# Expert token weights spread over the partitions by DMA from SBUF rows, and the second routed multiplication on GpSimd

## The chip, the cores and the metric

The kernel runs on one NeuronCore of a Trainium2 chip as one launch. The metric is device time in microseconds (us). The engines are TensorE (PE, with its weight loads shown as PEld), VectorE (DVE), ScalarE (ACT), GpSimd (POOL) and SyncE (SP, which only issues DMAs here). Each engine runs its own list of instructions in order and waits on semaphores. Data lies in SBUF (128 partitions) and in the eight PSUM banks, which TensorE writes.

## The reference

A vision-language block of two layers on 16 x 64 tokens of 128 features: cross attention and a convolutional FFN in layer 0, cross attention and a mixture of experts in layer 1, each after a layer norm and added to x with a tanh gate. The part that the change touches is the last one:

```python
def _L1_ffn_ref(x, gate_w, w1, w2, w3, sw1, sw2, sw3, expert_bias):   # 8 experts, top 2, DIM = HID = 128
    xf = x.reshape(-1, dim)
    scores = jax.nn.sigmoid(xf @ gate_w.T)
    _, sel = jax.lax.top_k(scores + expert_bias[None, :], 2)
    ...
    routed = xf[tok_idx] * scores_sorted[:, None]
    for e in range(8):
        h = jax.nn.silu(routed @ w1[e].T) * (routed @ w3[e].T)
        out_r = out_r + jnp.where(m, h @ w2[e].T, 0)
    shared = jax.nn.silu(xf @ sw1.T) * (xf @ sw3.T) @ sw2.T
    out = shared.at[tok_idx].add(out_r * scores_sorted[:, None])
```

Before it, in the same order: `x + tanh(g) * cross_attention(...)`, `x + tanh(g) * ffn(...)`, `x + tanh(g) * cross_attention_16_heads(...)`.

## The kernel before

The 1024 tokens are eight tiles of 128, in two groups of four tiles (512 tokens). The program is cut into steps such as `G.0.3` (step G, group 0, expert 3). Four tables at the top of the file (PE, ACT, DVE, POOL) list the steps of each engine in the order in which it runs them, and PE_BANKS gives the PSUM bank of each TensorE step. Nothing is scheduled while it runs: a step that waits holds up every step behind it on its engine. SP has no table; its DMAs stand in program order in the `sync` block.

The mixture of experts goes like this for a group g. The normed x is transposed (`xT3`), TensorE forms the gate's scores (`gate`), ScalarE a tanh (`gsig`), and VectorE works out which two experts each token goes to (`router`, L841 to L852); its result `cw` holds, per token (partition) and expert (column), the token's weight, zero for an expert that is not chosen. No token is gathered: every expert runs on all 512 tokens, multiplied by their weights. For that the weight of a token has to stand in all 128 partitions of a tile whose columns are tokens. Before the change this is done by products: `router` splits `cw` into three bf16 terms (L855 to L858), `cwT` transposes them (L1098), `cwT_out` copies them to SBUF (L626), and for each expert `cwb` multiplies by the 0/1 matrix `sel`, a bf16 product of 24 x 128 by 24 x 512 that leaves the weights of 512 tokens in all partitions of a PSUM bank. Then VectorE makes `xs = xT3 * weights` (L873) and `xs2 = xs * weights` (L874); TensorE makes `G = w1 xs` and `U = w3 xs2`, each one 128x512 fp32 product that the trace shows as two matmul rows; ScalarE makes silu(G) (L638), VectorE multiplies it by U (`hid`, L884), and TensorE adds the product with w2 to two accumulating banks (`f1`, `f1b`). Expert 0 is the shared one and takes xT3 itself. `xs` and `xs2` have three buffers each. `out` (L892) closes a pair of tiles and SP stores it (L368). kT1, the keys of layer 1's attention, are read last by the steps `S1`.

Of the kernel before, what the change touches and what calls it, by code (L numbers as in the profile page):

```python
# [6 lines left out]
    kT1.1.0 v1.1.0 v1.3.1 s2b.1 xT1.0 qT1.0.5 qT1.0.0 qT1.0.2 f0.1 qT1.0.6 qT1.0.7 qT1.0.1 qT1.0.4 qT1.0.3 xT1.1 S1.1
    qT1.1.7 qT1.1.2 S1.0 qT1.1.4 qT1.1.3 qT1.1.5 qT1.1.6 S1.2 P1T.2 qT1.1.1 P1T.0 qT1.1.0 S1.3 S1.4 P1T.3 S1.5 P1T.1
    pv1.1 pv1.0 P1T.6 y1.1 P1T.7 y1.0 pv1.3 P1T.4 S1.6 P1T.5 y1.3 P1T.11 pv1.2 P1T.8 S1.7 P1T.9 P1T.10 y1.2 pv1.5
    P1T.12 pv1.4 y1.5 P1T.13 P1T.14 y1.4 xT3.0 P1T.15 pv1.6 gate.0 pv1.7 y1.6 y1.7 cwT.0 U.0.0 cwb.0.1 cwb.0.5 cwb.0.3  # L10
    cwb.0.6 cwb.0.4 G.0.0 U.0.1 G.0.1 G.0.3 U.0.3 xT3.1 cwb.0.2 f1.0.0 G.0.4 gate.1 G.0.2 U.0.4 U.0.6 U.0.2 G.1.0
    G.0.6 f1.0.1 cwT.1 cwb.0.8 f1.0.2 G.0.5 U.0.5 cwb.1.2 f1.0.3 cwb.1.4 cwb.1.1 cwb.0.7 f1.0.4 G.0.8 U.0.8 G.0.7
    U.1.1 U.0.7 G.1.1 f1.0.5 G.1.2 f1.0.6 U.1.4 f1.0.7 U.1.2 f1.0.8 cwb.1.8 cwb.1.6 f1b.0 U.1.0 G.1.4 cwb.1.5 f1.1.0
    cwb.1.3 cwb.1.7 f1.1.1 G.1.5 U.1.5 G.1.3 f1.1.2 U.1.3 G.1.8 U.1.7 f1.1.3 G.1.6 f1.1.4 U.1.6 f1.1.5 G.1.7 f1.1.6
    U.1.8 f1.1.7 f1.1.8 f1b.1
"""
ACT = """
    kT1_out.0.1 kT1_out.0.2 kT1_out.0.5 kT1_out.0.4 kT1_out.0.0 gates kT1_out.0.3 kT1_out.0.7 kT1_out.0.6 kT1_out.1.7
    kT1_out.1.1 v1_out.3.0 lnT_out.0 v1_out.6.1 v1_out.2.1 cnT_out.0 kT1_out.1.6 sq.3 sq.2 sq.0 sq.1 lnT_out.1
    cnT_out.1 v1_out.5.1 kT1_out.1.2 sq.4 sq.5 qkT0_out.2 sq.7 qkT0_out.3 qkT0_out.1 qkT0_out.0 sq.6 v0_out.2  # L20
    qkT0_out.4 exp0.0 qkT0_out.5 exp0.1 qkT0_out.6 qkT0_out.7 v0_out.1 P0T_out.0 kT1_out.1.4 v0_out.0 P0T_out.1 exp0.2
    oT0_out.0.0 oT0_out.0.1 exp0.3 v1_out.0.0 P0T_out.2 v0_out.3 kT1_out.1.5 v1_out.1.1 kT1_out.1.3 v1_out.7.1 ln1.0
# [1149 lines left out]
```

## Time and profile before

| | us |
|---|---|
| median of 3 runs | 199.94 (199.81 to 200.73) |
| profiled execution, its own time | 200.57 |
| its span, first to last instruction | 198.8 |
| TensorE busy | 190.4, 96% of the span |
| VectorE, ScalarE, GpSimd busy | 141.6, 110.5, 64.0 |
| granted TensorE clock | full |

The span is what lies between the first and the last instruction; 200.57 less 198.8 lies around it. Busy shares tell which engine is full, the chain of waits tells which work set the end, and a stretch by stretch view tells where they differ. The DMA figures give packets (one contiguous run each) and the time that these took as a share of what 16 DMA engines have.

### The profile page before, as it was taken

The numbers are of one execution on the slowest core, as the hardware profiler recorded it, in microseconds if no ns is written. First come the engines' busy times: TensorE is split into PE (matmuls) and PEld (weight loads), VectorE is DVE, ScalarE is ACT, GpSimd is POOL, SyncE is SP. The second block draws the span as 40 slices with busy tenths as digits, with TensorE's granted clock in tenths as the row PEclk, the third lists the DMA queues.
The fourth block names the chain that finished last, engine by engine and source line by source line (L and its number), as shares of the span: only waits on it lengthen the run. The fifth ranks groups of instructions, "written<-read, shape, count | busy, mean of one in ns | idle before, by whom it ended". The sixth has DMA issues, their size and how long they took to land.

```text
span 198.8 us, 5182 instructions
## 1 busy us (share of the span) xinstructions
PE 190.4 (96%) x2112; PEld 126.0 (63%) x2112; DVE 141.6 (71%) x352; ACT 110.5 (56%) x225; POOL 64.0 (32%) x78
## 2 busy tenths in 40 slices
PE   7999999998999999899999999999999999999993
PEld 4435788763645555436578999989555654756663
DVE  1598567842658798765899999875799775669523
ACT  2577887898689555554967778754342222212110
POOL 7877696355061054050334355630200000000000
PEclk9999999999999999999999999999999999999999
DMA  5991000000040000700000000000000000010001
GB/s 176 342 335 70 3 2 0 5 3 0 0 119 3 0 0 0 241 0 5 0 3 7 5 3 3 3 3 0 3 2 0 0 3 0 0 53 0 3 0 53
DMA packets 3657, 7.20 MB, mean 36 GB/s; under 512 B 369, under 2 KB 1874, under 8 KB 3634
## 3 DMA queue, kind: packets, MB, share of 16 engines
q1 hardware_dynamic: 2912, 5.82, 8.9%
q10 hardware_dynamic: 722, 1.06, 1.6%
q8 instruction: 17, 0.28, 0.6%
q14 instruction: 6, 0.05, 0.1%
HBM read 6.35 MB, written 0.52 MB: 35 GB/s over the span
## 4 chain that ended last, share of the span: by engine, by line
PE 80%; DVE 7%; ACT 6%; POOL 3%; issue 2%; DVEq 0%
PE bank L904 68%; PE bank L900 9%; ACT layer L529 2%; PE bank L909 2%; ACT xn L548 2%; DVE xn L651 1%; POOL rs L432 1%; DVE stats L669 1%; DVE x L748 1%; ACT L577 1%; POOL xb L451 1%; DVE x L798 1%; POOL rs L435 1%; PE bank L1031 0%; DVE conv_ws L716 0%
## 5 line engine op out<-in xcount | busy, mean ns | idle before, releaser
L638 ACT ACTIVATE yz<-bank 128x512 f32<-128x512 f32 x18 | 10.6, 597 | 36.5 <-PE bank L904 36.3
L904 PE MATMUL bank<-v,wc 128*128 128x512 f32 x64 | 30.3, 595 | 0.0
L473 POOL TENSOR_TENSOR layer<-layer,rr 128x512 f32<-128x512 f32 x16 | 16.5, 1045 | 24.4 <-DVE rr L825 24.4
L904 PEld LDWEIGHTS bank<-w,yz 128*128 128x128 f32 x144 | 18.3, 191 | 7.6 <-issue 6.5
L884 DVE TENSOR_TENSOR yz<-yz,bank 128x512 f32<-128x512 f32 x18 | 12.3, 685 | 10.8 <-PE bank L904 7.0
L904 PE MATMUL bank<-w,yz 128*128 128x128 f32 x144 | 19.9, 281 | 0.0
L904 PEld LDWEIGHTS bank<-v,wc 128*128 128x128 f32 x64 | 11.2, 191 | 9.2 <-issue 8.8
L900 PE MATMUL bank<-ident,layer 128*128 128x128 f32 x104 | 15.9, 280 | 0.7 <-POOL layer L468 0.6
L904 PE MATMUL bank<-ctxT,wc 96*128 96x512 f32 x32 | 15.3, 600 | 0.6 <-issue 0.6
L904 PE MATMUL bank<-xT,w_q 128*128 128x512 f32 x32 | 15.1, 603 | 0.7 <-issue 0.7
L904 PE MATMUL bank<-wc,ctxT 96*128 96x512 f32 x32 | 15.6, 596 | 0.0
L904 PE MATMUL bank<-w_o,layer 128*128 128x128 f32 x128 | 15.6, 277 | 0.0
L904 PEld LDWEIGHTS bank<-w_o,layer 128*128 128x128 f32 x128 | 14.8, 192 | 0.1
L900 PEld LDWEIGHTS bank<-ident,layer 128*128 128x128 f32 x104 | 11.3, 141 | 3.2 <-issue 2.1
L873 DVE TENSOR_TENSOR v<-xT,bank 128x512 f32<-128x512 f32 x16 | 10.9, 682 | 3.3 <-PE bank L904 3.3
L591 ACT ACTIVATE yz<-bank 128x512 f32<-128x512 f32 x16 | 9.5, 595 | 6.1 <-PE bank L904 5.9
L503 ACT ACTIVATE kT<-bank 128x512 f32<-128x512 f32 x16 | 9.7, 604 | 5.7 <-PE bank L904 5.7
L804 DVE TENSOR_REDUCE nm<-bank 128x8 f32<-128x512 f32 x16 | 10.5, 675 | 3.3 <-PE bank L904 3.3
L614 ACT ACTIVATE layer<-bank 128x512 f32<-128x512 f32 x16 | 8.9, 595 | 4.8 <-PE bank L904 4.8
L595 ACT ACTIVATE layer<-layer 128x512 f32<-128x512 f32 x16 | 10.1, 630 | 2.4 <-DVE layer L816 2.3
L874 DVE TENSOR_TENSOR v<-v,bank 128x512 f32<-128x512 f32 x16 | 11.0, 687 | 0.6
L816 DVE TENSOR_TENSOR layer<-bank,nm 128x512 f32<-128x512 f32 x16 | 10.8, 680 | 0.8 <-PE bank L900 0.4
(157 smaller groups left out, 374.9 us busy)
## 6 DMA issues: line engine op xcount, KB each, us to landing
wc<-in_w_dram SPq DMA_DIRECT2D x2, 576.0 KB, 4.3
w<-in_w_dram SPq DMA_DIRECT2D x1, 576.0 KB, 3.6
x<-in_x_dram ACTq DMA_DIRECT2D x2, 256.0 KB, 5.4
...
out_dram<-xq SPq DMA_DIRECT2D x4, 128.0 KB, 1.8
...
```

Source lines behind the costliest of these rows:

```text
L473: done(pool.tensor_tensor(e, e, rr1[:, u, :].unsqueeze(2).broadcast_to([P, C1, HD]), ALU.mult), *step)
L503: done(act.activation(kT1[:, g, c, :], ps("kT1", g, c)[:, :], ACT.Copy), *step)
L591: done(act.activation(qT1[:, g, c, :], ps("qT1", g, c)[:, :], ACT.Copy), *step)
L595: done(act.activation(E1[:, u % 4, :], E1[:, u % 4, :], ACT.Exp, scale=HD**-0.5), *step)
L638: done(act.activation(sl[:, i % 3, :], ps("G", g, e)[:, :], ACT.Silu), *step)
L804: done(dve.tensor_reduce(nm1[:, u, :], grouped(ps("S1", u // 2, n=u % 2)[:, :], HD), AX.X, ALU.max, negate=True), *step)
L816: done(dve.tensor_tensor(grouped(E1[:, u % 4, :], HD), grouped(ps("S1", u // 2, n=u % 2)[:, :], HD), nm1[:, u, :].unsqueeze(2).broadcast_t ...
L873: link(dve.tensor_tensor(xs[:, i % 3, :], xT3[:, half_tokens(g)], b[:, :], ALU.mult))
L874: done(dve.tensor_tensor(xs2[:, i % 3, :], xs[:, i % 3, :], b[:, :], ALU.mult), *step)
L884: done(dve.tensor_tensor(hd[:, i % 4, :], sl[:, i % 3, :], ps("U", g, e)[:, :], ALU.mult), *step)
L900: i = pe.transpose(out[0:n_out, n * P:(n + 1) * P], src, ident[:, :])
L904: return pe.matmul(out, lhsT, rhs, start=start, stop=stop, skip_group_check=True)
```

## The change

Four things change. The weights of the tokens are transposed in fp32 (`cwT` is now 8 rows of 1024) and each expert's row is copied by a DMA, with a source of one SBUF partition that is read 128 times, to all partitions of `cwb`, which lies where kT1 was. There are 16 such DMAs of 256 KB, eight for each group, all on SP's queue. VectorE makes `xs` from two SBUF tiles. GpSimd makes `xs2`. The constants `identb` and `sel` are gone, and with them six instructions at the start of GpSimd's list. All four step tables and the bank table are new.

```diff
-    cwT.0 U.0.0 cwb.0.1 cwb.0.5 cwb.0.3 cwb.0.6 cwb.0.4 G.0.0 U.0.1 G.0.1 ...
+    xT3.0 y1.5 gate.0 G.0.0 U.0.0 P1T.12 y1.4 P1T.13 cwT.0 f1.0.0 pv1.6 y1.7 G.0.1 ...
@@ tiles
-        cres = sb("cres", [P, T, E])
-        cs = sb("cs", [P, T, 24], bf16)
-        cwT = sb("cwT", [24, T * P], bf16)
+        cwT = sb("cwT", [E, T * P])
+        cwb = kT1
@@ sync
             sp.dma_start(w3[:, :, :], w3_d.rearrange("p (e d) -> p e d", d=P)).then_inc(s["in_w3"], 16)
+            for g in range(2):
+                for t in tiles(g):
+                    need(sp, "S1", t)
+                need(sp, "cwT_out", g)
+                for e in range(1, EN):
+                    sp.dma_start(cwb[:, g, e - 1, :], cwT[e - 1:e, half_tokens(g)].unsqueeze(1).broadcast_to([1, P, HN])
+                                 ).then_inc(s[f"in_cw{g}_{e}"], 16)
@@ gpsimd
-                    link(pool.memset(identb[:, :], 0.0))
-                    link(pool.affine_select(out=identb[:, :], in_=identb[:, :], compare_op=ALU.not_equal, fill=1.0,
-                                            base=0, pattern=[[-1, P]], channel_multiplier=1))
-                    i = pool.memset(sel[:, :, :], 0.0)
-                    for n in range(3):
-                        i = pool.affine_select(out=sel[:, :, :], in_=sel[:, :, :], compare_op=ALU.not_equal,
...
+                elif name == "xs2":
+                    g, e = a
+                    i = g * E + e - 1
+                    need(pool, "xs", g, e)
+                    if i >= 3:
+                        need(pool, "U", (i - 3) // E, (i - 3) % E + 1)
+                    done(pool.tensor_tensor(xs2[:, i % 3, :], xs[:, i % 3, :], cwb[:, g, e - 1, :], ALU.mult), *step)
@@ scalar
-                    done(act.activation(cwT[:, half_tokens(a[0])], ps("cwT", a[0])[0:24, 0:256].bitcast(bf16),
+                    done(act.activation(cwT[:, half_tokens(a[0])], ps("cwT", a[0])[0:E, :], ACT.Copy), *step)
@@ vector
-                    link(dve.tensor_copy(cs[:, tt, 0:8], cw[:, tt, :]))
-                    link(dve.tensor_tensor(cres[:, tt, :], cw[:, tt, :], cs[:, tt, 0:8], ALU.subtract))
-                    link(dve.tensor_copy(cs[:, tt, 8:16], cres[:, tt, :]))
-                    done(dve.tensor_tensor(cs[:, tt, 16:24], cres[:, tt, :], cs[:, tt, 8:16], ALU.subtract), *step)
...
-                    dve.wait_ge(*at["cwb", g, e])
                     if i >= 3:
                         old = ((i - 3) // E, (i - 3) % E + 1)
                         need(dve, "G", *old)
-                        need(dve, "U", *old)
+                        need(dve, "xs2", *old)
...
-                    b = ps("cwb", g, e)
-                    link(dve.tensor_tensor(xs[:, i % 3, :], xT3[:, half_tokens(g)], b[:, :], ALU.mult))
-                    done(dve.tensor_tensor(xs2[:, i % 3, :], xs[:, i % 3, :], b[:, :], ALU.mult), *step)
+                    wait(dve, s[f"in_cw{g}_{e}"], 16)
+                    b = cwb[:, g, e - 1, :]
+                    done(dve.tensor_tensor(xs[:, i % 3, :], xT3[:, half_tokens(g)], b, ALU.mult), *step)
@@ tensor
-                        i = pe.transpose(out[0:24, m * HD:(m + 1) * HD].bitcast(bf16), cs[:, t, :], identb[:, :])
-                elif name == "cwb":
-                    i = mm(out[:, :], sel[:, e - 1, :], cwT[:, half_tokens(g)])
+                        i = pe.transpose(out[0:E, m * P:(m + 1) * P], cw[:, t, :], ident[:, :])
...
-                        need(pe, "xs", g, e)
+                        need(pe, "xs" if name == "G" else "xs2", g, e)
```

TensorE's list around the first router, before. L1098 is `cwT.0`, `w_o,layer` is `y1`, `xT,wc` is G or U of the shared expert, `cwT,sel` is `cwb`, and `v,wc` is G or U of a routed expert.

```order
L904 MATMUL bank<-w_o,layer 128x128 x16
L1098 MATMUL bank<-identb,cs 24x128 x4
L904 MATMUL bank<-xT,wc 128x512
L904 MATMUL bank<-cwT,sel 128x512 x5
L904 MATMUL bank<-xT,wc 128x512
L904 MATMUL bank<-v,wc 128x512 x4
L900 MATMUL bank<-ident,xn 128x128 x4
```

The same place after the change; `layer,v` is `pv1`, `w,yz` is `f1`, `ident,layer` is a transpose of attention weights, `ident,xn` is `xT3.1`.

```order
L896 MATMUL bank<-ident,layer 128x128 x4
L1093 MATMUL bank<-ident,cw 8x128 x4
L900 MATMUL bank<-w,yz 128x128 x4
L900 MATMUL bank<-layer,v 64x64 x32
L900 MATMUL bank<-w_o,layer 128x128 x8
L900 MATMUL bank<-v,wc 128x512
L900 MATMUL bank<-w_o,layer 128x128 x8
L900 MATMUL bank<-v,wc 128x512 x5
L896 MATMUL bank<-ident,xn 128x128 x4
L900 MATMUL bank<-v,wc 128x512 x2
```

The products with `sel` are gone, the first router stands ahead of the last attention work, and between its transposes and the first routed product there are one `f1`, one `pv1` and one `y1`. By the tables the five routed products that follow `y1.6` are `G.0.4 U.0.3 G.0.2 U.0.2 U.0.1`, and the two behind `xT3.1` are `G.0.3 G.0.5`.

TensorE's list around the second router, after the change; `w,xT` is `gate.1` and L1093 is `cwT.1`. By the tables the three routed products ahead of `gate.1` are `U.0.5 U.0.4 G.0.8`.

```order
L900 MATMUL bank<-v,wc 128x512 x3
L900 MATMUL bank<-w,xT 128x8 x4
L900 MATMUL bank<-v,wc 128x512
L900 MATMUL bank<-w,yz 128x128 x4
L900 MATMUL bank<-v,wc 128x512
L900 MATMUL bank<-w,yz 128x128 x4
L1093 MATMUL bank<-ident,cw 8x128 x4
L900 MATMUL bank<-v,wc 128x512
L900 MATMUL bank<-xT,wc 128x512
```

So the second group's scores are formed behind `G.0.8`, which needs the last of the first group's eight copies; before the change `gate.1` stood behind `G.0.4`, the third routed expert in its order.

TensorE's end of the list after the change, from `G.1.8` (the first row) on.

```order
L900 MATMUL bank<-v,wc 128x512
L900 MATMUL bank<-w,yz 128x128 x10
L900 MATMUL bank<-v,wc 128x512
L900 MATMUL bank<-w,yz 128x128 x4
L900 MATMUL bank<-v,wc 128x512
L900 MATMUL bank<-w,yz 128x128 x4
L900 MATMUL bank<-v,wc 128x512
L900 MATMUL bank<-w,yz 128x128 x4
L900 MATMUL bank<-v,wc 128x512
L900 MATMUL bank<-w,yz 128x128 x4
L900 MATMUL bank<-v,wc 128x512
L900 MATMUL bank<-w,yz 128x128 x8
```

Behind `G.1.8`, which needs the sixteenth copy, stand five further G or U products (`U.1.6 U.1.7 G.1.6 G.1.7 U.1.8`), the `f1` steps from `f1.1.1` on and `f1b.0`. Before the change the list ended with `G.1.7 f1.1.6 U.1.8 f1.1.7 f1.1.8 f1b.1` too, but with no transfer to wait for.

## Rows read from the trace of the kernel before

**Rows 1.** Page: engines, busy us, share of the span, instructions.

```profile
PE 190.4 (96%) x2112; PEld 126.0 (63%) x2112; DVE 141.6 (71%) x352; ACT 110.5 (56%) x225; POOL 64.0 (32%) x78
```

**Rows 2.** Chain that ended last, by time: start, us, what.

```profile
140.84 6.73 PE bank L904 x17
...
157.53 37.88 PE bank L904 x180
```

**Rows 3.** A stretch of the experts' part: us, busy us of PE, PEld, DVE, ACT, POOL.

```profile
141.80:157.50 15.70, 15.70 (x64) 8.47 (x63) 14.70 (x33) 5.35 (x9) 1.10 (x2) 1.00 0.01 2
```

**Rows 4.** Timeline, first router to first routed product: start, us, engine, line.

```profile
138.55 0.19 DVE L852 SCALAR_TENSOR_TENSOR cw<-rank,sc 128x32 f32<-128x32 f32 x1
...
139.44 0.19 DVE L858 TENSOR_TENSOR cs<-cres,cs 128x32 bf16<-128x32 f32 x1
...
140.45 0.39 PE L1098 MATMUL bank<-identb,cs 128*24 128x128 bf16 x4
...
140.88 0.59 ACT L626 ACTIVATE cwT<-bank 24x512 bf16<-24x512 bf16 x1 [2.98 <-PE bank L1098]
...
141.83 1.25 PE L904 MATMUL bank<-cwT,sel 24*128 24x512 bf16 x5
...
143.01 1.12 PE L904 MATMUL bank<-xT,wc 128*128 128x512 f32 x2
```

**Rows 5.** DMA issues, one HBM row to 128 partitions: KB, us to landing.

```profile
yz<-in_rows_dram SPq DMA_DIRECT2D x1, 384.0 KB, 11.1
```

**Rows 6.** DMAs of 15 to 17 us: GB/s in 40 slices; packets, MB, share.

```profile
GB/s 553 307 512 369 307 492 389 532 369 184 553 184 307 307 184 184 62 184 61 0 61 61 0 61 0 61 0 0 0 0 0 0 0 0 0 0 0 0 0 0
...
q1 hardware_dynamic: 119, 0.31, 40.2%
```

**Rows 7.** DMAs of 54 to 62 us in 40 slices: GB/s of all 16 engines.

```profile
GB/s 0 0 0 0 138 207 115 23 138 300 392 415 369 461 346 46 0 0 0 0 0 0 0 0 0 0 0 0 0 0 0 0 0 0 0 0 0 0 0 0
```

**Rows 8.** Page: DMA issues, the result's: KB each, us from issue to landing.

```profile
out_dram<-xq SPq DMA_DIRECT2D x4, 128.0 KB, 1.8
```

**Rows 9.** Groups by line and form: busy us, mean ns.

```profile
L904 PE MATMUL bank<-cwT,sel 24*128 24x512 bf16 x16 | 4.8, 379 | 0.0
L874 DVE TENSOR_TENSOR v<-v,bank 128x512 f32<-128x512 f32 x16 | 11.0, 687 | 0.6
L873 DVE TENSOR_TENSOR v<-xT,bank 128x512 f32<-128x512 f32 x16 | 10.9, 682 | 3.3 <-PE bank L904 3.3
L757 DVE TENSOR_TENSOR xn<-xn,scale_x 128x512 f32<-128x512 f32 x2 | 1.4, 692 | 0.1
L473 POOL TENSOR_TENSOR layer<-layer,rr 128x512 f32<-128x512 f32 x16 | 16.5, 1045 | 24.4 <-DVE rr L825 24.4
```

**Rows 10.** Timeline, TensorE: the second router, two lone sel products, the end.

```profile
150.11 0.95 PE L904 MATMUL bank<-w,xT 128*128 128x8 f32 x8
...
151.75 0.17 DVE L841 TENSOR_SCALAR sc<-ez 128x32 f32<-128x32 f32 x1
...
154.35 0.19 DVE L852 SCALAR_TENSOR_TENSOR cw<-rank,sc 128x32 f32<-128x32 f32 x1
...
160.59 0.38 PE L904 MATMUL bank<-cwT,sel 24*128 24x512 bf16 x1
...
160.90 1.16 PE L904 MATMUL bank<-w,yz 128*128 128x128 f32 x8
...
188.48 1.05 PE L904 MATMUL bank<-w,yz 128*128 128x128 f32 x8
...
190.23 1.05 PE L904 MATMUL bank<-w,yz 128*128 128x128 f32 x8
```

**Rows 11.** Timeline, the last instructions of VectorE.

```profile
195.62 0.88 DVE L892 SCALAR_TENSOR_TENSOR xq<-bank,gates,x 128x256 f32<-128x256 f32 x2 [1.00 <-PE bank L904]
```

**Rows 12.** Timeline, GpSimd and TensorE at the start.

```profile
3.98 3.54 POOL L403 TENSOR_SCALAR_AFFINE_SELECT sel<-sel 24x1024 bf16<-24x1024 bf16 x3
...
5.30 9.04 PE L904 MATMUL bank<-ctxT,wc 96*128 96x512 f32 x20 [0.57 <-issue]
```

More of the change, by code:

```diff
@@ L7 @@
[L7 to L15, printed above, removed]
+    kT1.0.0 kT1.0.1 kT1.0.5 kT1.0.7 kT1.0.6 kT1.0.2 kT1.0.3 kT1.0.4 cnT.0 kT1.1.1 v1.2.1 lnT.0 v1.5.1 cnT.1 qk0.3
+    qk0.2 qk0.0 lnT.1 qk0.1 v0.0 qk0.4 qk0.6 qk0.5 qkT0.3 qkT0.2 v0.2 qk0.7 qkT0.0 qkT0.1 v1.7.1 S0.0 qkT0.4 v0.1
@@ new lines @@
+    y1.0 P1T.2 S1.5 S1.4 pv1.1 P1T.4 P1T.7 P1T.5 y1.1 pv1.2 S1.7 P1T.6 P1T.9 y1.2 pv1.3 P1T.11 P1T.8 P1T.10 y1.3 pv1.4
+    pv1.5 P1T.15 P1T.14 S1.6 pv1.7 xT3.0 y1.5 gate.0 G.0.0 U.0.0 P1T.12 y1.4 P1T.13 cwT.0 f1.0.0 pv1.6 y1.7 G.0.1 y1.6
+    G.0.4 U.0.3 G.0.2 U.0.2 U.0.1 xT3.1 G.0.3 G.0.5 f1.0.1 U.0.5 U.0.4 G.0.8 gate.1 G.0.7 f1.0.2 U.0.7 f1.0.3 cwT.1
+    U.0.8 U.1.0 U.0.6 G.0.6 G.1.0 f1.0.4 G.1.2 G.1.3 U.1.2 f1.0.5 G.1.1 f1.0.6 U.1.1 G.1.4 f1.0.7 U.1.4 U.1.3 U.1.5
+    G.1.5 f1.0.8 f1.1.0 G.1.8 f1.1.1 f1b.0 f1.1.2 U.1.6 f1.1.3 U.1.7 f1.1.4 G.1.6 f1.1.5 G.1.7 f1.1.6 U.1.8 f1.1.7
@@ L16 @@
+    f1.1.8 f1b.1
 """
 ACT = """
[L18 to L22, printed above, removed]
@@ new lines @@
+    qT1_out.1.7 qT1_out.1.5 P1T_out.0 qT1_out.1.4 exp1.4 P1T_out.1 qT1_out.1.6 exp1.3 qT1_out.1.3 exp1.2 oT1_out.0.0
+    oT1_out.0.1 qT1_out.1.0 qT1_out.1.1 exp1.5 exp1.7 P1T_out.3 P1T_out.2 exp1.6 oT1_out.1.1 oT1_out.1.0 P1T_out.4
+    P1T_out.5 exp1.11 exp1.9 P1T_out.7 oT1_out.2.1 exp1.8 oT1_out.2.0 P1T_out.6 P1T_out.9 exp1.10 oT1_out.3.0
+    oT1_out.3.1 P1T_out.8 exp1.15 exp1.14 P1T_out.10 P1T_out.11 oT1_out.4.1 oT1_out.4.0 oT1_out.5.1 P1T_out.15
+    P1T_out.14 oT1_out.5.0 xT3_out.0 exp1.12 exp1.13 gsig.0 silu.0.0 P1T_out.12 oT1_out.7.1 P1T_out.13 cwT_out.0
@@ L53 @@
-    norm1.15 rstd.3.1
+    consts2 consts1 consts0 rstd.0.0 rstd.0.1 biases xb.0.1 xb.0.0 rq.1 rq.0 rq.2 rq.3 norm0.0 norm0.1 wtap norm0.3
+    norm0.2 rstd.1.0 rstd.1.1 tap.0.0 tap.0.1 tap.1.1 tap.1.0 xb.1.0 rstd.2.0 xb.1.1 rstd.2.1 norm1.0 norm1.1 norm1.3
+    norm1.2 norm1.4 norm1.5 norm1.7 norm1.6 norm1.9 norm1.11 norm1.8 norm1.10 norm1.15 norm1.14 rstd.3.0 norm1.12
+    norm1.13 xs2.0.1 xs2.0.2 xs2.0.3 rstd.3.1 xs2.0.4 xs2.0.5 xs2.0.6 xs2.0.8 xs2.0.7 xs2.1.2 xs2.1.3 xs2.1.5 xs2.1.1
+    xs2.1.4 xs2.1.7 xs2.1.6 xs2.1.8
@@ L97 @@
            "qT1": "qT1_out", "S1": "sub1", "P1T": "P1T_out", "pv1": "oT1_out", "y1": "x3", "xT3": "xT3_out",
-           "gate": "gsig", "cwT": "cwT_out", "cwb": "xs", "G": "silu", "U": "hid", "f1": "out"}
+           "gate": "gsig", "cwT": "cwT_out", "G": "silu", "U": "hid", "f1": "out"}
 def results(step):
```

81 lines of the change are left out of this document (35 added, 46 removed), and 9 rows, old and new, of the table PE_BANKS.

## Prediction

> **What bounds the kernel now.** I read the page's busy shares first, then the chain of waits in order of time, then the stretches of the experts' part, and last the DMA views. The shares say that TensorE is full: 190.4 us of a span of 198.8 [rows 1]. The chain says where: from 140.84 us on it is TensorE nearly without a break, and its last piece runs 37.88 us from 157.53 [rows 2]. So here a microsecond taken from TensorE is a microsecond of the kernel, and anything else counts only if TensorE has to wait for it. Second is VectorE, busy 14.70 of 15.70 us just behind the first router [rows 3]. The DMA engines do nothing in the experts' part but store the result. The change asks just them for something new: 16 copies of 256 KB on which every routed product hangs.
>
> **The question of price: one copy.** A copy is 128 packets of 2 KB, one to each partition, and all 128 read the same SBUF partition. No row of before shows that. The nearest by shape is the broadcast of one HBM row to 128 partitions [rows 5]; in the stretch in which its packets land all engines together move about 360 GB/s in the first 0.8 us (mean of the first 16 slices) [rows 6]. Were an SBUF row read like that, a copy would take 262 KB / 360 GB/s = 0.7 us. The other end is that the one partition serves one engine at a time. In those rows an engine moves 0.31 MB in 40.2% of 2 us x 16, 24 GB/s [rows 6]; then a copy takes 10.9 us. In the fastest slice of the loading of w2 the 16 engines move 461 GB/s, 28.8 each [rows 7]; by that it is 9.1 us. I take 10.0 us, between the two serial prices, and not 0.7. The reason is where the bytes come from: in every row an SBUF partition is written or read by one packet at a time of its own, 24 to 29 GB/s, and even TensorE takes 2 KB from each partition only every 0.45 us (20 matmul rows of 96x512 in 9.04 us [rows 12]), 4.5 GB/s. The fast end asks one partition for 360 GB/s, over ten times what any row shows a partition to give. The HBM row is nearest in shape, but its source is no partition; so it gives the lower end and a rival, not the value.
>
> The Trainium skill (SBUF — State Buffer, "Door 1: The DMA port swizzle") says that DMA bandwidth depends on how many of 16 SBUF ports the partitions reach, 27.2 GB/s for one port; a source of one partition is behind one port, so an estimate from that page is 9.6 us a copy. No run here shows it for reads. It speaks against this change; the sum below would be 6.4 us less by it.
>
> **What goes from TensorE.** Sixteen products with `sel`. Five in a row take 143.01 - 141.83 = 1.18 us, 0.24 each [rows 4]; a lone one 160.90 - 160.59 = 0.31 [rows 10]. By the old table they stand in runs of 5, 1, 1, 1, 3, 2, 1, 2: eleven or so at 0.24 to 0.27 and the rest at 0.31, together 4.3 us. The transposes stay, now in fp32; four cost 0.1 us more, twice. Net 4.1 us.
>
> **What goes from VectorE and ScalarE.** The split of `cw`, from 138.74 to 139.63, 0.9 us [rows 4], twice; the second products, 16 x 0.687 = 11.0 us [rows 9]. None of it was on the end's path; the first stretch of 14.70 of 15.70 gets air. The first product reads two SBUF tiles in place of a PSUM bank; the nearest row with two SBUF inputs takes 692 ns against 682 [rows 9], nothing.
>
> **What GpSimd gets.** 16 multiplications of 128x512, 1045 ns each by its own row of that shape [rows 9], 16.7 us, where it was idle. U now waits 1.1 us behind xs instead of 0.7; per expert TensorE has G, U and f1, about 2.6 us, so with copies in time this stays hidden. At the start six constant instructions go, 3.54 us of them the chain on `sel` [rows 12], but `ident` comes later behind four others; TensorE's first product starts at 5.30 for its own reasons. I cost that at nothing, and the new order of the front, up to the first router, at 0 with 2 us either way: TensorE is 96% full before and its list holds the same steps.
>
> **What stands on the path: the copies.** First issue: `cw` is ready at 138.74 in before, then transposes, and `cwT_out` 0.59 [rows 4]. Without the 0.9 us of the split and with `pv1.6`, `y1.6`, `y1.7` behind it, `cwT_out` ends and SP issues at about 140.0. A small store takes 1.8 us to land [rows 8], of which its 128 KB at 360 GB/s are 0.4, so 1.4 is the fixed part.
>
> - Group 0: 140.0 + 1.4 + 8 x 10.0 = 221.4 for the last landing. G.0.8 stands ahead of `gate.1`, so the second group's weights can't exist earlier.
> - From there to the second group's first issue: xs 0.7, G.0.8 0.9, `gate.1` 0.95, then tanh and hand-overs 0.7 (150.11 + 0.95 to 151.75), the router to the end of `cw` 2.8 (151.75 to 154.54) [rows 10], transposes and `cwT_out` 1.2. Together 7.2: 228.6. The DMA queue is empty meanwhile.
> - Group 1: 228.6 + 1.4 + 80.0 = 310.0.
> - Behind the last landing: xs.1.8 0.8; then by the table six products G or U and seven whole and three half `f1`. A pair of f1 and G or U takes 190.23 - 188.48 = 1.75 us [rows 10], 0.875 each, so 14.5 x 0.875 = 12.7. From TensorE's end (195.4) to the end of the span is 3.4, two VectorE instructions and the store [rows 11]. 310.0 + 0.8 + 12.7 + 3.4 = 326.9.
>
> The work of TensorE, ScalarE, VectorE and GpSimd lies beside the copies: TensorE has about 2.6 us for every 10 of copy. The 4.1 us it saves are worth nothing then. Around the span lie 200.57 - 198.8 = 1.8 us, so the profiled execution takes 328.7; the median of before lies 0.6 below its profiled one, which gives **328 us**, 64% slower. With 9.1 and 10.9 us a copy it is 314 and 342; the first issue and the gap add 3 either way.
>
> **Rivals.**
>
> 1. *The copies run in parallel, as from HBM (faster).* For it: rows 6, and that the packets go to 128 different partitions on 16 engines. Against it: the source. A copy then takes 0.7 us, eight take 6, and an expert's 2.6 us of TensorE hides every one but the first. Between the transposes and G.0.1 stand f1, pv1 and y1, about 2.9 us, against 0.7 for `cwT_out`, 2.1 for issue and landing and 0.7 for xs: a wait of 0.6. 200.6 - 4.1 + 0.6 = 197.1 for the profiled one, **196.5** as a median, 193.5 to 199.
>
> 2. *Parallel copies, but the second multiplication takes the place of what was saved (no change or slower).* Place: xs on VectorE and xs2 on GpSimd, both now with two SBUF inputs. Price: if each xs has to sit out one xs2 of 1.05 us, 16 x 1.05 = 16.8 us more on VectorE against 12.8 taken away (11.0 + 1.8), net 4; if that lands in TensorE's chain the saving is gone: **200.5**. It decides from the point at which xs and xs2 of neighbouring experts overlap most of the time. For it: VectorE is the second fullest. Against: neither row of rows 9 shows a slow case. 
>
> 3. *Half serial (slower).* If engines drift apart and work on two copies with different source rows at once, both groups' stretches halve: 328 - 80 = **248**. For it: 16 independent engines with all eight copies queued. Against it: all begin together and each copy is shared evenly.
>
> 4. *The change does not do what it says*: if the copies did not depend on the router they could lie earlier, but they wait for `cwT_out` and for S1, and TensorE for xs; I give this nothing.
>
> **Chances.** Serial copies 52%, half serial 13%, parallel with the gain 27%, parallel with the gain lost 8%. Forecast 328. The likeliest case's own range is 308 to 345. For 8 in 10 the range must reach the parallel cases: 195.5 to 345 leaves out about a third of rival 1, and a copy above 11 us. Under half a percent, 1 us, this kernel's measurement does not tell from no change. Faster: rival 1 less its upper edge, 24%. Same: 6%. Slower: 52 + 13 and the upper half of rival 2, 70%.
>
> **What will show it.** In the profile after: the median landing of `kT<-cwT` and the time of its packets. Serial: each 2 KB packet takes over 1 us in place of 0.09, and the landings of one group come 10 us apart. VectorE's L870 then waits for that DMA nearly all of 8 x 10 us, twice, and the chain of waits is DMA for some 160 us. TensorE's slices from 140 us on read 2 to 3 tenths. There is a gap of about 7 us without packets between the groups. Parallel: packets stay near 0.1 us, TensorE reads 9 throughout, and the waits, if any, stand at G.0.1 and at U behind L466. The forecast is wrong if a copy lands within 3 us of its issue; then the sum is that of rival 1 or 2. It is wrong in size if landings come at another spacing than 9 to 11 us, or if the second router runs before the first group's last copy.

## The result and the profile after

Four runs of the changed kernel gave a median of 320.44 us (319.75 to 321.05), beside 200.25 us before: a ratio of 1.600, 95% interval 1.594 to 1.606. The profiled execution took 320.69 us, with a span of 319.0. The prediction was 328, with 308 to 345 as the likeliest case's own range and 195.5 to 345 as the range for 8 in 10. Medians and ratios in this document leave out executions that took over 1.5% more than the fastest of the same kernel.

The page of the kernel after: shares of the engines; the span in 40 slices (PE busy in tenths, granted clock in tenths, DMA busy in tenths, GB/s); the new groups; the chain by engine; the copies.

```profile
PE 200.0 (63%) x2096; PEld 132.9 (42%) x2096; DVE 130.1 (41%) x328; ACT 109.2 (34%) x225; POOL 78.5 (25%) x88
...
PE   8999999999999999935000960049402130059296
...
PEclk9999999999999999985655877557855575559689
DMA  7900002000040000089988989820998899898201
GB/s 248 326 1 3 4 1 76 0 0 0 2 153 3 4 4 2 2 28 28 27 29 34 28 27 27 27 10 0 29 27 27 27 35 27 27 27 27 27 16 35
...
q1 hardware_dynamic: 5216, 10.01, 46.9%
...
PE 40%; SPq 29%; DMA 20%; DVE 4%; ACT 3%; POOL 2%; issue 2%; DVEq 0%
...
L870 DVE TENSOR_TENSOR v<-xT,kT 128x512 f32<-128x512 f32 x16 | 11.0, 692 | 132.5 <-DMA kT<-cwT 130.9
L466 POOL TENSOR_TENSOR v<-v,kT 128x512 f32<-128x512 f32 x16 | 20.2, 1267 | 141.0 <-DVE v L870 133.4
...
kT<-cwT SPq DMA_DIRECT2D x16, 256.0 KB, 32.0
```

TensorE was full at 96% before [rows 1] and is at 63% now; half of the chain (29% + 20%) is the copies. `xs` (L870) waited 130.9 us for them. In the second half of the span the GB/s row stands mostly at 27 to 29, with the DMA row at 8 and 9 tenths: the DMA engines are busy, and move next to nothing.

The chain after, by time (start, us, what). "SPq" is SP's queue. Of a group's issues the first two take 0.55 and 0.60 us, the third 6.77, and the fourth and most of the others 9.59, the time of one copy: the queue holds only a few of them.

```profile
135.75 6.77 SPq L369
142.57 9.59 SPq L369
...
180.41 30.58 DMA kT<-cwT
211.96 9.09 PE bank L900 x30
301.00 14.49 PE bank L900 x76
```

Where [rows 2] had one piece of TensorE of 37.88 us from 157.53 on, there are now two blocks of copies, a gap between them and a tail. The same in stretches (start:end, us, busy us of PE, PEld, DVE, ACT, POOL, granted clock, DMA share, GB/s):

```profile
146.50:211.00 64.50, 17.43 (x48) 9.80 (x48) 9.17 (x20) 3.58 (x6) 8.85 (x8) 0.63 0.87 28
211.00:222.20 11.20, 10.24 (x37) 7.08 (x38) 5.17 (x12) 1.98 (x4) 2.49 (x2) 0.63 0.00 0
222.20:300.10 77.90, 22.41 (x73) 12.46 (x71) 7.84 (x12) 4.07 (x7) 8.83 (x7) 0.64 0.85 27
```

Ten microseconds of DMA inside the first block (packets, MB, share of 16 engines):

```profile
q1 hardware_dynamic: 150, 0.27, 90.6%
```

That is 16 x 10 x 0.906 = 145 us of engine time for 150 packets, 0.97 us each. In the HBM broadcast of before it was 16 x 2 x 0.402 = 12.9 us for 119 packets, 0.11 us each [rows 6].

### The profile page after: what moved, and what is told of

Same layout as the page of the kernel before. It is cut to its first block, busy times and chain, and to the rows that moved or that the text cites. A ratio compares the mean times of both kernels' runs of the same rounds, so it can differ in the third digit from the quotient of the medians.

```text
span 319.0 us, 5148 instructions
## 1 busy us (share of the span) xinstructions
PE 200.0 (63%) x2096; PEld 132.9 (42%) x2096; DVE 130.1 (41%) x328; ACT 109.2 (34%) x225; POOL 78.5 (25%) x88
## 4 chain that ended last, share of the span: by engine, by line
PE 40%; SPq 29%; DMA 20%; DVE 4%; ACT 3%; POOL 2%; issue 2%; DVEq 0%
PE bank L900 32%; SPq L369 29%; DMA kT<-cwT 20%; PE bank L896 6%; POOL rq L439 1%; PE bank L905 1%; ACT layer L532 1%; DVE v L870 0%; ACT xn L551 0%; ACT cwT L629 0%; PE bank L1093 0%; POOL rs L428 0%; DVE biased L844 0%; DVE stats L671 0%; PE bank L1027 0%
## 5 line engine op out<-in xcount | busy, mean ns | idle before, releaser
L900 PE MATMUL bank<-v,wc 128*128 128x512 f32 x64 | 41.9, 773 | 112.9 <-DVE v L870 112.9
L900 PEld LDWEIGHTS bank<-v,wc 128*128 128x128 f32 x64 | 13.7, 247 | 124.3 <-issue 90.7
L870 DVE TENSOR_TENSOR v<-xT,kT 128x512 f32<-128x512 f32 x16 | 11.0, 692 | 132.5 <-DMA kT<-cwT 130.9
L466 POOL TENSOR_TENSOR v<-v,kT 128x512 f32<-128x512 f32 x16 | 20.2, 1267 | 141.0 <-DVE v L870 133.4
L900 PEld LDWEIGHTS bank<-w,yz 128*128 128x128 f32 x144 | 22.1, 225 | 9.7 <-issue 6.3
L476 POOL TENSOR_TENSOR layer<-layer,rr 128x512 f32<-128x512 f32 x16 | 16.5, 1042 | 27.4 <-DVE rr L827 27.3
L900 PE MATMUL bank<-w,yz 128*128 128x128 f32 x144 | 22.1, 308 | 0.0
L880 DVE TENSOR_TENSOR yz<-yz,bank 128x512 f32<-128x512 f32 x18 | 12.2, 683 | 15.4 <-PE bank L900 9.7
L900 PE MATMUL bank<-w_o,layer 128*128 128x128 f32 x128 | 16.7, 287 | 0.0
L900 PEld LDWEIGHTS bank<-w_o,layer 128*128 128x128 f32 x128 | 16.2, 204 | 1.1 <-issue 1.0
L900 PE MATMUL bank<-lnT,yz 128*128 128x504 f32 (+1 forms) x24 | 10.8, 591 | 0.0
```

The costliest lines, as they stand in the source:

```text
L466: done(pool.tensor_tensor(xs2[:, i % 3, :], xs[:, i % 3, :], cwb[:, g, e - 1, :], ALU.mult), *step)
L476: done(pool.tensor_tensor(e, e, rr1[:, u, :].unsqueeze(2).broadcast_to([P, C1, HD]), ALU.mult), *step)
L870: done(dve.tensor_tensor(xs[:, i % 3, :], xT3[:, half_tokens(g)], b, ALU.mult), *step)
L880: done(dve.tensor_tensor(hd[:, i % 4, :], sl[:, i % 3, :], ps("U", g, e)[:, :], ALU.mult), *step)
L900: return pe.matmul(out, lhsT, rhs, start=start, stop=stop, skip_group_check=True)
```

## The experiments

Two theories stood at first. Theory A: all sixteen engines read one SBUF partition, or what lies in front of it, and that gives 27 GB/s whoever asks. Rival B: the price is one per packet, or lies in the drift of the engines. Later it was to be told apart whether the single partition or a group of partitions is the limit, what the rest of the change is worth, and whether a version exists that beats both kernels.

### Half the bytes

```
- sp.dma_start(cwb[:, g, e - 1, :], cwT[e - 1:e, half_tokens(g)] ...)
+ sp.dma_start(cwb[:, g, e - 1, 0:HN // 2], cwT[e - 1:e, <first half of the tokens>] ...)
```

As many packets, half as large; the other half of the weights stays what lay there.

> The changed kernel, but each copy moves only the first 256 of its 512 columns (packets of 1 KB, still 128 from one partition); the other half of the weights keeps stale numbers. Theory (the source partition gives bytes at a fixed rate, 27 GB/s as 256 KB in 9.59 us): copies 4.8 us apart, the kernel 16 x 4.8 = 77 us shorter than its 320.7, near 244 us. Rival (each packet pays a fixed turn at the partition, whatever its size): copies stay 9.6 us apart, 320 us.

Measured: 245.23 us (one run; before beside it 200.19). The time goes with the bytes, not with the number of packets: 75.5 us less than 320.7 for 2.1 MB less, 27.8 GB/s. A price per packet, whatever its size, falls.

### Two sources in turn

```
- for e in range(1, EN):
+ for e in (1, 5, 2, 6, 3, 7, 4, 8):
```

> The changed kernel, but the eight copies of a group are issued in the order of experts 1, 5, 2, 6, 3, 7, 4, 8, so that neighbours read from partitions 0-3 and 4-7 by turns. Theory (every engine works its copies in order and all share one source evenly, so two copies are hardly ever under way at once): the last landing of a group moves little; at the one such switch there is now the spacing is 8.9 instead of 9.6 us, so 7 switches give at most 5 us a group, the kernel 310 to 321 us. Rival (half serial: engines drift apart and two sources are read at once): 8 copies in about 40 us, the kernel near 245 us.

Measured: 267.98 us. GB/s of this kernel in 40 slices of its span:

```profile
GB/s 224 316 149 2 4 2 1 87 5 0 0 0 2 181 4 5 2 5 2 2 18 39 44 57 55 53 44 10 0 3 28 38 58 54 54 55 29 20 20 42
```

The order of the issues alone took 53 us away. The rate rises to 57, twice the 27 of before. In stretches of 2 us it is 26, 27 and 30 from 138 to 144 us, and 59, 61 and 52 from 150 to 156. That fits engines that start in step on one source and drift apart until two sources are read at once; the drift itself was not looked at engine by engine. So "all in step", on which I had bet for this run, is wrong. In the changed kernel the same drift between copies 1 to 4 would gain nothing. What the sources 0 to 3 share was not shown yet.

### Four sources of one group, and four of four groups

`cw` is written eight times side by side, so that each expert's row stands in 8 partitions, and each copy is four DMAs of 32 destinations.

```
+ for q in range(4):
+     row = e - 1 + 32 * (q % 2)          # first kernel
+     row = e - 1 + 8 * q                 # second kernel
+     sp.dma_start(cwb[32 * q:32 * q + 32, g, e - 1, :], cwT[row:row + 1, ...].broadcast_to([1, 32, HN]))
```

> Each copy is cut into four DMAs of 32 destination partitions; the weights are kept in 64 rows, eight times over, and the quarters read by turns from partitions e-1 and e-1+32, which by the SBUF page lie behind the same port. Theory (the port limits): still 9.6 us an expert, near 321 us. Rival (the single partition limits): two sources at once, 4.8 us an expert, near 245 us. The router's last step is 0.5 us longer.

Measured: 320.56 us, that is the changed kernel's time to 0.1 us, though every copy now has two source partitions, 32 apart.

> As the run with quarters on one port, with only the source rows changed: the quarters read from partitions e-1, e+7, e+15 and e+23, behind four ports by the SBUF page. Theory (the port limits and 32 packets over 16 engines are so few that neighbouring DMAs overlap): 2.4 us an expert at best, at 0.55 us for each issue on SP's queue 2.2 us of issue, so 3 to 5 us an expert and 215 to 245 us. Rival 1 (all engines keep step, so one source at a time is read whatever its port): 9.6 us, near 321 us. Rival 2 (the queue limits, not the source): the same time as with one port.

Measured: 226.59 us. Ten microseconds (145 to 155) of this kernel's DMA (packets, MB, share of 16 engines):

```profile
q1 hardware_dynamic: 568, 0.77, 89.2%
```

Both kernels issue the same 64 DMAs with the same number and size of packets; only the source partitions differ. Theory A is shown in a narrower form: the limit is not a partition but a group of partitions, of which e and e + 32 are in one, and e, e + 8, e + 16, e + 24 in four. 77 GB/s in this window and up to 89 elsewhere is about three times 27, not four; what keeps it from four was not tried.

The Trainium skill (SBUF — State Buffer, "Door 1: The DMA port swizzle") puts partitions 0 to 3 and 32 to 35 behind one port, 4 to 7 behind a second and 8 to 11 behind a third, and gives a port 27.2 GB/s. All runs here agree: rows 1 to 4 one after the other at 27, rows 1 and 5 at once at up to 58, 32 apart no gain, 8 apart a gain. Four ports would give 109 GB/s, an estimate from that figure; these four sources reached 89, and the measurement counts.

### One HBM row as the source: the ceiling of the rest

```
- cwT[e - 1:e, half_tokens(g)].unsqueeze(1).broadcast_to([1, P, HN])
+ rows_d[:, 268:268 + HN].broadcast_to([P, HN])
```

> The 16 copies have the same shape and the same waits, but read one row of the HBM tensor in_rows in place of a row of cwT; the routed weights are then not the router's. It is the ceiling of the rest of the change. If the source (one SBUF port) is the whole cause: copies take a few us from issue to landing, the first issue stands at 134.5 us as now, TensorE is full behind it, and the time is 194 to 197.5 us, that is what the prediction's first rival gives (196.5). If the write side (128 rows of cwb) or the number of packets were a part of the cause, packets stay at several times 84 ns and the time is over 210. If the two-input instructions of VectorE and GpSimd block each other (second rival), it is 199.5 to 202, with waits of TensorE in front of U.

Measured: 207.31 us (206.39 to 208.79), ratio to before 1.032, interval 1.024 to 1.040. None of the three ranges that I had given holds it (194 to 197.5, 199.5 to 202, over 210). Nor does it bear out my first rival: the source is no SBUF partition any more, and the time is not 196.5. Its page:

```profile
L870 DVE TENSOR_TENSOR v<-xT,kT 128x512 f32<-128x512 f32 x16 | 15.5, 976 | 19.8 <-DMA kT<-in_rows_dram 15.0
...
kT<-in_rows_dram SPq DMA_DIRECT2D x16, 256.0 KB, 8.3
```

Its DMAs from 140 to 143 us:

```profile
DMA packets 258, 0.47 MB, mean 156 GB/s; under 512 B 29, under 2 KB 29, under 8 KB 258
```

A copy from here runs at 156 GB/s, 1.7 us, not at the 360 of rows 6, and lands 8.3 us after its issue (the median), since others stand in the queue ahead of it. `xs` still waited 15.0 us for copies. And `xs` takes 976 ns in place of 692.

### Through HBM

```
  need(sp, "cwT_out", g)
+ sp.dma_start(cw_d[g], cwT[:, half_tokens(g)])       # 16 KB, and SP waits for it
- ... cwT[e - 1:e, ...]
+ ... cw_d[g, e - 1:e, :].broadcast_to([P, HN])
```

> Correct weights by a detour: SP stores the 8 rows of a group (16 KB) from cwT to HBM, waits for that, and then copies each row from HBM to all partitions. Against the run with an HBM row as a stand-in it adds one store and its landing per group, about 2 us by the result's store (1.8 us), in front of G.0.1 and of G.1.1, where TensorE has at the first about 1 us of other work left and at the second about 2. Port theory: 1 to 5 us above the stand-in, 196 to 201 us. If storing 8 rows of 2 KB from 8 neighbouring partitions were slow too (one port): 16 KB at 27 GB/s is 0.6 us more, the same range. Over 210 only if waits of several us per group arise that the theory has no place for.

Measured: 201.43 us (200.90 to 202.38, 10 runs), ratio 1.004, interval 1.001 to 1.007. It is 6 us faster than the stand-in although it does a store more, where I had it 1 to 5 us slower; 201.43 lies just above the range that I gave. Its DMAs from 139 to 142 us:

```profile
DMA packets 515, 0.94 MB, mean 312 GB/s; under 512 B 58, under 2 KB 58, under 8 KB 515
```

Eight different HBM rows give 312 GB/s, one row for all eight 156. So the stand-in was no ceiling; it had a slow case of its own. What in it is slow (the one row, or where that tensor lies) was not tried.

The timeline of VectorE in the same kernel, four of its `xs` in three rows (start, us):

```profile
142.30 1.14 DVE L873 TENSOR_TENSOR v<-xT,kT 128x512 f32<-128x512 f32 x1 [0.27 <-DMA kT<-cw_saved_dram]
...
149.78 0.68 DVE L873 TENSOR_TENSOR v<-xT,kT 128x512 f32<-128x512 f32 x1
...
152.66 2.83 DVE L873 TENSOR_TENSOR v<-xT,kT 128x512 f32<-128x512 f32 x2
```

GpSimd ran three `xs2` from 141.24 to 146.24, and three from 150.14 to 154.95. Of the `xs` shown, those inside these stretches take 1.14 and, as the mean of the last two, 1.42 us; the one that began at 149.78, ahead of the second stretch, took 0.68.

### Through HBM, with the second multiplication on VectorE

```
+ link(dve.tensor_tensor(xs[:, i % 3, :], xT3[...], b, ALU.mult))      # G waits for both products
+ done(dve.tensor_tensor(two(i), xs[:, i % 3, :], b, ALU.mult), *step)
- POOL: xs2.0.1 ... xs2.1.8
```

> As the detour through HBM, but the second multiplication is back on VectorE, right behind the first, with 6 buffers; GpSimd has none of the 16. If GpSimd's multiplications cost nothing (they lie beside TensorE's work): within 1 us of the detour kernel. If GpSimd's 1.27 us per product delay U, or it and VectorE block each other: 1.5 to 4 us faster than the detour kernel. If VectorE becomes tight (16 x 0.69 = 11 us more on it): up to 2 us slower.

Measured: 205.98 us (205.62 to 207.82), ratio 1.026, interval 1.020 to 1.033; 4.5 us slower than the kernel before this one, more than any of the three expectations. The groups of its page:

```profile
L910 PE MATMUL bank<-v,wc 128*128 128x512 f32 x40 | 22.5, 654 | 10.3 <-DVE layer L880 10.0
...
L879 DVE TENSOR_TENSOR v<-xT,kT 128x512 f32<-128x512 f32 x16 | 11.0, 687 | 14.6 <-DMA kT<-cw_saved_dram 11.1
```

`xs` is back at 687 ns, so the slow instructions do come from GpSimd beside them. But my edit let G wait for the second product also (10.0 us of TensorE's waiting stands at L880, the second product). It measured that as well as what it was made for, and says nothing on which engine should do `xs2`. The profiled execution took 207.82 us, 5.4 more than that of the kernel before; 1.6 of these lie ahead of the experts (the store is issued at 137.30 in place of 135.72), and their cause is open.

### Sixteen source partitions in SBUF

```
- i = pe.transpose(out[0:E, ...], cw[:, t, :], ident[:, :])
+ i = pe.transpose(out[:, ...], cw[:, m, :], ident[:, :])          # cw: the 8 columns 16 times
- cwT[e - 1:e, half_tokens(g)].unsqueeze(1).broadcast_to([1, P, HN])
+ cwT[e - 1::E, half_tokens(g)].unsqueeze(1).broadcast_to([16, 8, HN])
```

> cw is written 16 times side by side (128 columns), so that the transposes leave each expert's row in 16 partitions, 8 apart, and the DMA of one expert reads 16 partitions, each for 8 destinations; no store to HBM, correct weights. VectorE has four products of 128 elements per partition in place of one of 32, about 0.5 to 1 us more per group in the router. If the rate belongs to a group of source partitions (one 27 GB/s, four of them 226.6 us in all), the 16 sources reach at least the same four groups: a copy takes 2.4 us or less and the time is 200 to 224 us; if they reach eight, 1.2 us a copy and 200 to 206; were 16 destinations' packets limited elsewhere, it would stay at 226 or more. Below the detour kernel (201.4) only if the store and its wait (about 1.5 us, twice) outweigh VectorE's extra work.

Measured: 201.20 us (200.84 to 203.28, 10 runs), ratio 1.004, interval 1.000 to 1.008. From the page:

```profile
L878 DVE TENSOR_TENSOR v<-xT,kT 128x512 f32<-128x512 f32 x16 | 15.8, 1001 | 14.9 <-DMA kT<-cwT 9.8
...
kT<-cwT SPq DMA_DIRECT2D x16, 256.0 KB, 4.9
```

Two stretches of the same kernel (columns as above):

```profile
134.00:180.00 46.00, 38.71 (x232) 24.13 (x233) 29.18 (x53) 11.36 (x21) 19.37 (x16) 1.00 0.42 92
...
140.00:145.00 5.00, 3.52 (x20) 2.49 (x20) 4.48 (x8) 0.60 (x1) 3.75 (x3) 1.00 0.98 220
```

220 GB/s, eight times 27.5: a copy is 262 KB / 220 GB/s = 1.2 us. By the port table of the Trainium skill (SBUF — State Buffer, "Door 1: The DMA port swizzle") these 16 partitions reach 8 of the 16 ports; the rate agrees. The whole loss of 120 us was the choice of source partitions; with the rows repeated in 16 partitions the changed kernel is level with the one before. It is not faster, although TensorE's work is less: from 134 to 180 us it is busy 38.7 of 46 us, where before it was full.

### The second router earlier, three times

```
PE:  xT3.1 G.0.3 G.0.5 gate.1 f1.0.1 U.0.5 U.0.4 G.0.7 f1.0.2 cwT.1 U.0.7 f1.0.3 G.0.8 U.0.8 ...
DVE: ... xs.0.7 router.1 xs.0.8 hid.0.5 hid.0.4 hid.0.7 ...
ACT: ... silu.0.4 gsig.1 silu.0.5 silu.0.7 cwT_out.1 silu.0.8 ...
```

First on the changed kernel itself, with its slow copies, to test the gap:

> The changed kernel with its slow copies, and only the order of the second router moved ahead as above. The prediction put a gap without copies between the groups (7.2 us; it was 11.2). If that gap is the second router waiting behind the last copy of group 0, then with router.1 ahead of xs.0.8 the second group's copies are issued before the queue is empty: 16 copies in one row, 9.6 us apart, last landing 12 us earlier (288 in place of 300), time 307 to 310 us. If instead TensorE's lowered clock or ScalarE's order set the gap, a good part of it stays: 312 to 320.

Measured: 313.60 us (one run), 7 us less, not the 10 to 13 expected. The time lies in the second range of the expectation (the lowered clock or ScalarE's order, 312 to 320). Its timeline (start, us) around the last copy of group 0:

```profile
208.34 1.02 PE L1104 MATMUL bank<-ident,cw 128*8 128x128 f32 x4
...
211.51 0.69 DVE L881 TENSOR_TENSOR v<-xT,kT 128x512 f32<-128x512 f32 x1 [4.16 <-DMA kT<-cwT]
...
213.49 0.60 ACT L651 ACTIVATE yz<-bank 128x512 f32<-128x512 f32 x1 [24.95 <-DVE yz L891]
213.99 0.57 ACT L640 ACTIVATE cwT<-bank 8x512 f32<-8x512 f32 x1
```

The transposes were done at 209.4, two microseconds ahead of the last landing. But ScalarE had silu.0.7 in front of `cwT_out.1`; silu.0.7 waited for its buffer until hid.0.4, and that stood behind xs.0.8 on VectorE, which waited for the last copy. So the gap was the second router behind the last copy and, once that was moved, ScalarE's order: between the last landing and the next copy's issue (214.6) there are 3.1 us in place of 11.1. I had left one link of the chain in place.

Then on the kernel with sixteen sources, and there with `xs2` on VectorE too, now as a step of its own (G doesn't wait for it):

> As the kernel with 16 source partitions, and the second router's steps are moved ahead: on TensorE gate.1 from behind G.0.8 to behind G.0.5, cwT.1 from behind f1.0.3 to behind f1.0.2, G.0.8 behind f1.0.3; on VectorE router.1 in front of xs.0.8; on ScalarE likewise. In the detour kernel TensorE idles 2.8 us at the second group's first products. If that wait is the latency of router, transposes and copy behind a late gate.1, it goes: 2 to 3.5 us faster than the same kernel without the move. If VectorE and GpSimd are the bound there (their instructions with two SBUF inputs took 1.42 us where they ran side by side, in place of 0.69), the wait only moves: within 1 us.

> As the last, but the second multiplication is a step of VectorE right behind the first (G doesn't wait for it), with 6 buffers, and GpSimd has none. If side-by-side work of VectorE and GpSimd is what makes xs 0.92 and xs2 1.42 us on average, xs falls to 0.69 and each xs2 costs VectorE 0.69: VectorE has no more than about 2 us per expert against TensorE's 2.6, and the time is 0 to 4 us below the last kernel. If VectorE is the bound in the experts' part anyway, it is up to 4 us above it.

Measured: 201.23 us (199.97 to 201.94), ratio 1.001, interval 0.998 to 1.005; and 201.40 us (200.41 to 203.20), ratio 1.004, interval 1.001 to 1.007. Neither differs from the 201.20 without these edits. In the first the wait only moved. Its timeline has GpSimd's `xs2.0.8` and `xs2.0.7`, in this order, and then U.0.7, which needs the second of them (start, us):

```profile
157.35 2.50 POOL L477 TENSOR_TENSOR v<-v,kT 128x512 f32<-128x512 f32 x2 [4.04 <-DVE v L889]
...
159.99 1.10 PE L919 MATMUL bank<-v,wc 128*128 128x512 f32 x2 [2.54 <-POOL v L477]
```

The early router took VectorE 4.4 us (152.16 to 156.59) in front of xs.0.8. GpSimd's list, which I had not changed, has `xs2.0.8` ahead of `xs2.0.7`, so that it waited 4.04 us for xs.0.8 and U.0.7 waited for it too, though its own xs.0.7 (151.03) lay ahead of the router. In the second kernel `xs` takes 687 ns again (page, and below it the stretch):

```profile
L894 DVE TENSOR_TENSOR v<-xT,kT 128x512 f32<-128x512 f32 x16 | 11.0, 687 | 10.3 <-DMA kT<-cwT 7.8
```

```profile
134.00:180.00 46.00, 39.05 (x233) 24.02 (x234) 33.98 (x68) 11.25 (x21) 1.26 (x2) 1.00 0.42 92
```

So the blocking between GpSimd and VectorE is real, 16 x (1001 - 687) ns = 5.0 us of VectorE, and yet taking it away in this manner gained nothing: VectorE then has 16 products more, and TensorE waited about as much as in the kernel with sixteen sources (6.95 of 46 us from 134 to 180, after 7.3). The run exchanges one load of VectorE for another, so it doesn't tell what the blocking alone costs.

### The waits taken away by order alone

From the waits in the last traces: TensorE does G.0.2, U.0.1, U.0.2 ahead of G.0.4, and U.0.3, G.0.3 ahead of xT3.1; `cwT_out.1` goes ahead of silu.0.7; hid.0.5 and hid.0.4 ahead of xs.0.8, xs.1.1 ahead of xs.1.5; and

```
- for e in range(1, EN):
+ for e in (range(1, EN), (2, 3, 1, 5, 6, 4, 7, 8))[g]:
```

> The kernel with 16 source partitions, the second router early and both multiplications on VectorE, with the waits that its trace and that of the second router's run show taken away by order alone: TensorE does G.0.2, U.0.1, U.0.2 ahead of G.0.4, U.0.3 and G.0.3 ahead of xT3.1 (1.4 us of waiting at 142.9); ScalarE empties cwT.1 ahead of silu.0.7, which waited for hid.0.4 (2.3 us); VectorE does hid.0.5 and hid.0.4 ahead of xs.0.8, and xs.1.1 ahead of xs.1.5, as TensorE needs them (1.8 us); the second group's copies are issued in the order of use. If these waits are separate and TensorE is the bound else, they give up to 4 us: 197 to 199.5 us, faster than the kernel before (200.5). If the experts' part is bound by VectorE (16 x 1.4 us and 18 x 0.68 in some 40 us) or by the first group's copies, the waits come back elsewhere: 200 to 202.

Measured: 198.47 us (198.12 to 199.08, 5 runs) beside 200.57, ratio 0.989, interval 0.987 to 0.992. From the page, the shares; then its stretch from 140 to 180 us, and last the same stretch of the kernel before:

```profile
PE 185.1 (94%) x2096; PEld 124.2 (63%) x2096; DVE 141.2 (72%) x350; ACT 108.8 (55%) x225; POOL 58.3 (30%) x72
```

```profile
140.00:180.00 40.00, 35.85 (x151) 20.91 (x152) 32.14 (x63) 9.31 (x17) 1.26 (x2) 1.00 0.40 94
```

```profile
140.00:180.00 40.00, 40.00 (x175) 22.49 (x174) 30.24 (x60) 10.91 (x18) 1.26 (x2) 1.00 0.03 8
```

It is faster than both kernels, by 1.1% against the one before. From 134 to 180 us TensorE is idle for 5.4 us, after 7.0 in the last kernel; the changes of order were made together, so what each of them gave is not known. TensorE's busy time is 185.1 us, 5.3 below the 190.4 of rows 1, but of that only 2.1 us came out at the end: 4.2 us of the stretch from 140 to 180 are still idle, where in the kernel before TensorE was full. Before, there was no DMA between the router and the first routed product; now there is one, 3.3 us from its issue (135.90) to the first `xs` (139.20) in the kernel with sixteen sources, and the work left over to cover it is short. No run had the mended orders with `xs2` on GpSimd, so which engine should do `xs2` stays open.

## Why the prediction was right, and where its terms were off

The likeliest case held: serial copies, from one place in SBUF, at about 27 GB/s. The sum, term by term, against the profiled span of 319.0 (predicted 326.9):

- First issue 134.5, predicted 140.0: -5.5. The step that I costed at 0 with 2 us either way, the new order of the front, was mis-sized. The new order moves `gate.0` ahead of attention work: it starts at 127.55 in place of 134.60. The router ended at 133.06, against 138.74 in rows 4, and `cwT_out` ran at 133.85 for 0.59 us.
- Group 0 took 76.6 us from first issue to last landing (211.1), predicted 81.4: -4.8. Landings came 9.6 us apart, predicted 10.0, and two of the seven distances were shorter, 9.1 and 7.6. The shorter ones fit what the two sources in turn showed: at the change from copy 4 to copy 5 the engines that are ahead read from a second group of partitions. In stretches of 2 us the rate is 41 GB/s from 172 to 176, beside the landing of copy 4 (174.7), and 59 from 260 to 262, where copy 4 of the second group is due; every other stretch of 2 us from 158 to 180 and from 244 to 268 has 25 to 32. Which engines were ahead, and why the 7.6 stands at the end, was not looked at. The Trainium skill (SBUF — State Buffer, "Door 1: The DMA port swizzle") gives one port 27.2 GB/s, an estimate of 9.6 us a copy; the measured distance agrees with it.
- The gap was 11.1 us, predicted 7.2: +3.9. G.0.8 took 2.04 us where I had 0.9 and `gate.1` 1.72 where I had 0.95, since TensorE had been idle for 21 us and was granted 0.50 of the clock (1.2 GHz) up to 219; and the transposes began at 220.89, 2.3 us after the router's end at 218.58, behind four steps of TensorE's own list. Neither was in the sum. That the gap is the second router behind the last copy, the early second router showed: it fell from 11.1 to 3.1 us, and the rest was ScalarE's order.
- Group 1 took 77.9 us, predicted 81.4: -3.5, again since the copies were 9.6 us apart and not 10.0.
- The tail was 0.9 + 14.5 + 3.5 = 18.9 us, predicted 16.9: +2.0. TensorE's part took 14.5 where I had 12.7; its first products ran at half the clock (301.00, 2.04 us for a G).

The timeline after, in order of time (start, us), with what GpSimd ran beside the first router, the router's sum (L844), `cwT_out`, the first and the last `xs` of group 0, the gap and the first product of the tail:

```profile
128.58 2.04 POOL L476 TENSOR_TENSOR layer<-layer,rr 128x512 f32<-128x512 f32 x2 [5.32 <-DVE rr L827]
...
129.69 0.98 DVE L844 TENSOR_TENSOR biased<-sc,rows 128x32 f32<-128x32 f32 x1
...
133.85 0.59 ACT L629 ACTIVATE cwT<-bank 8x512 f32<-8x512 f32 x1
...
146.47 0.69 DVE L870 TENSOR_TENSOR v<-xT,kT 128x512 f32<-128x512 f32 x1 [12.00 <-DMA kT<-cwT]
...
211.12 0.69 DVE L870 TENSOR_TENSOR v<-xT,kT 128x512 f32<-128x512 f32 x1 [6.86 <-DMA kT<-cwT]
...
211.96 2.04 PE L900 MATMUL bank<-v,wc 128*128 128x512 f32 x2 [21.42 <-DVE v L870]
213.79 1.72 PE L900 MATMUL bank<-w,xT 128*128 128x8 f32 x8
...
215.99 0.19 DVE L844 TENSOR_TENSOR biased<-sc,rows 128x32 f32<-128x32 f32 x1
...
218.39 0.19 DVE L854 SCALAR_TENSOR_TENSOR cw<-rank,sc 128x32 f32<-128x32 f32 x1
...
220.89 0.60 PE L1093 MATMUL bank<-ident,cw 128*8 128x128 f32 x4
...
222.20 1.11 SPq L369 DMA_DIRECT2D kT<-cwT  x2
...
301.00 2.04 PE L900 MATMUL bank<-v,wc 128*128 128x512 f32 x2 [6.29 <-DVE v L870]
```

And the clock in the gap (a stretch, columns as above; the clock is the third number from the end):

```profile
214.00:217.00 3.00, 3.00 (x11) 2.18 (x10) 1.14 (x4) 0.80 (x2) 0.38 (x1) 0.50 0.00 0
```

Together -5.5 - 4.8 + 3.9 - 3.5 + 2.0 = -7.9, the whole difference. So part of the closeness is luck, errors that cancel: the gap and the tail were 5.9 us too cheap, the copies and the front 13.8 too dear.

Of the other terms: VectorE's first product took 692 ns as its nearest row said (L757 [rows 9]). GpSimd's took 1267 ns, not the 1045 of L473. That row reads one full tile and one small one spread over it; a row with two full tiles is the one to take, and the kernel before has one (groups by form):

```profile
L462 POOL TENSOR_TENSOR yz<-yz 128x504 f32<-128x504 f32 x4 | 5.0, 1257 | 11.6 <-DVE yz L766 11.6
```

In this kernel the difference cost nothing, since U waited for copies. What TensorE saves I had at 4.1 us; its busy time in the last kernel, at full clock nearly throughout, is 5.3 below that of before.

Of the rivals: the first (as from HBM, 196.5, 27%) was wrong twice. Its source is not read like that, and with a fast source the time is 201.2 to 201.4 and not 196.5, since I allowed one wait of 0.6 us where the traces show about 7 us of idle TensorE from 134 to 180 us, 5.9 of it, in the kernel with sixteen sources, in front of products that wait for `xs`. Its price came true only in part, after the orders were mended, at 198.5. The second (GpSimd and VectorE, 200.5) named a mechanism that these runs show: `xs` 1001 ns beside GpSimd, 687 without it. The Trainium skill (SBUF — State Buffer, "Who interferes with whom") has it as a shared port pair that one of the two locks; the lengthened instructions agree with that. Its time is near the 201.2 to 201.4, but its price isn't what was measured: it had 16.8 us more for VectorE, and `xs` took 5.0 us more. How much of the lost gain is this blocking and how much the orders, no run separates. The third (half serial, 248, 13%) asked only for different source rows. Different rows are not enough: they have to be in different groups of partitions, and then two copies are read at once as it supposed, with 268 us.
